# State space: the outputs of a turn turned batch by batch in the next turn, vectors spread by groups; attention: norms with two scalars, sums straight from PSUM

**Profile.** One profiled execution on the slowest core, in us unless ns is written; L12 is line 12 of the kernel. 1 busy time (PEld: TensorE's weight loads), 2 busy tenths in 40 slices (PEclk: granted clock), 3 DMA queues, 4 the chain that ended last, 5 costly groups with the idle time before them and its releaser, 6 DMA issues. The chain is left out here.

```text
span 3238.6 us, 55004 instructions
## 1 busy us (share of the span) xinstructions
PE 2840.4 (88%) x20256; PEld 2088.7 (64%) x20256; DVE 1784.8 (55%) x3600; ACT 1553.6 (48%) x2715; POOL 1693.8 (52%) x1974
## 2 busy tenths in 40 slices
PE   5999999999999998589998369898989869689998
PEld 2455445555555455379997258687877858579997
DVE  1557667666667667434443544655647347434443
ACT  3666656656566664144543244343526235344543
POOL 5566666666666663167776702020202037667775
PEclk9999999999999998789999579999999979789999
DMA  4741111111110101054542541414233068454542
GB/s 141 216 132 34 34 34 34 34 34 34 34 34 34 34 27 51 22 188 143 182 142 94 195 141 26 159 46 139 67 116 90 16 215 274 158 189 140 183 141 91
DMA packets 216868, 331.45 MB, mean 102 GB/s; under 512 B 37207, under 2 KB 125401, under 8 KB 215120
## 3 DMA queue, kind: packets, MB, share of 16 engines
q1 hardware_dynamic: 195920, 274.18, 27.6%
q0 software_dynamic: 16384, 45.99, 3.7%
q10 hardware_dynamic: 4352, 8.39, 0.7%
HBM read 206.70 MB, written 126.44 MB: 103 GB/s over the span
## 5 line engine op out<-in xcount | busy, mean ns | idle before, releaser
L399 POOL TENSOR_SCALAR a_e<-a_e 128x512 f32<-128x512 f32 x640 | 402.1, 628 | 114.3 <-ACT a_e L714 64.1
L714 ACT ACTIVATE a_e<-a_ps 128x512 f32<-128x512 f32 x640 | 330.2, 604 | 264.6 <-PE a_ps L506 264.3
L934 DVE TENSOR_TENSOR a_weight<-a_ps,keep 128x512 int32<-128x512 int32 x640 | 396.8, 683 | 87.4 <-PE a_ps L531 87.4
L1140 PE MATMUL e_ps<-e_w_halves,e_hT 128*128 128x256 f32 x3072 | 376.2, 284 | 0.0
L1140 PEld LDWEIGHTS e_ps<-e_w_halves,e_hT 128*128 128x128 f32 x3072 | 370.6, 192 | 0.2
L1125 PE MATMUL e_ps<-e_rowsT,e_w_halves 128*128 128x512 f32 x1536 | 358.7, 393 | 4.2 <-DVE e_rowsT L1173 4.2
L708 ACT ACTIVATE a_weight<-a_weight 128x2048 f32<-128x2048 f32 x160 | 305.4, 1909 | 110.2 <-DVE a_weight L934 110.2
L1160 ACT ACTIVATE e_ps<-e_ps,e_b 128x512 f32<-128x512 f32 x256 | 169.5, 662 | 371.2 <-PE e_ps L1125 357.8
L1125 PEld LDWEIGHTS e_ps<-e_rowsT,e_w_halves 128*128 128x128 f32 x1536 | 289.4, 190 | 64.0 <-issue 5.0
L1446 POOL TENSOR_TENSOR s_tbd<-s_qv,head_of 128x2048 f32<-128x2048 f32 x8 | 32.2, 4049 | 540.5 <-ACT s_qv L1678 540.5
L1179 DVE TENSOR_TENSOR e_hT<-e_ps,e_hT 128x512 fp32r<-128x512 f32 x256 | 177.0, 692 | 213.1 <-ACT e_hT L1162 213.1
(11 more groups left out here) (245 smaller groups left out, 5475.2 us busy)
## 6 DMA issues: line engine op xcount, KB each, us to landing
e_w<-in_w SPq DMA_DIRECT2D x64, 1024.0 KB, 10.6
rows<-a_row SPq DMA_DIRECT2D x8, 4128.0 KB, 30.8
e_rows<-rows SPq DMA_DIRECT2D x32, 1032.0 KB, 5.0
s_hb<-hT SPq DMA_DIRECT2D x64, 512.0 KB, 4.0
yT<-s_yts SPq DMA_DIRECT2D x64, 256.0 KB, 2.0
o_yT<-yT SPq DMA_DIRECT2D x16, 1024.0 KB, 6.6
a_x<-in_x SPq DMA_DIRECT2D x16, 512.0 KB, 5.1
a_xres<-in_x SPq DMA_DIRECT2D x16, 512.0 KB
```

The source lines that it names most:

```text
L399: pool.tensor_scalar(unit, unit, HIGH, LOW, ALU.min, ALU.max).then_inc(clip_step, 1)
L714: act.activation(e_ring[:, G % E_RING, r, :], ps[:, unit_no["E", n, g, r] % BANKS, :], ACT.Exp, scale=0.25).then_inc(exp_done, 1)
L934: dve.tensor_tensor(w_ring[:, G % W_RING, r, :].bitcast(I32), ps[:, unit_no["W", n, g, r] % BANKS, :].bitcast(I32), keep[:, KEEP[g % 5], : ...
L1140: last = pe.matmul(ps[:, 6 + t % 2, 0:D], hT[:, a, j, t * P:(t + 1) * P], w2_halves[:, b, j, :], start=((a, b, j) == terms[0]), stop=((a, ...
```

**Old kernel.**

| what | value |
|---|---|
| time, median of 3 | 3238.53 us |
| the profiled execution | 3240.27 us, its span 3238.6 us |
| busy share of the span | PE 88%, PEld 64%, DVE 55%, POOL 52%, ACT 48% |
| mean granted clock of TensorE | 0.931 |
| attention, 0 to 1194 us | PE busy 1106.27 us, POOL 782.75, DVE 763.68, ACT 707.63; clock 0.98 |
| front of the second turn, 2057 to 2135 us | PE busy 67.95 us, DVE 63.91, ACT 48.48 |
| the 16 us behind it, 2135 to 2151 us | PE busy 12.37 us, DVE 14.04, POOL 15.70; clock 0.79 |
| its rest, 2151 to 2235 us | PE busy 80.02 us, DVE 25.42, POOL 6.68; clock 1.00 |

**Task.**

```python
x = x + attn_a(layernorm(x), w_qkv, w_ky, w_proj)   # x: 16 x 512 x 256, 16 heads of 16
x = x + ffn(layernorm(x), Wg, bg, W1, b1, W2, b2)   # 16 experts, top 1, capacity 512, hidden 1024
x = x + attn_b(layernorm(x), ...)                   # the state space
x = x + ffn(layernorm(x), ...)                      # the same experts again

def attn_a(x):                                      # q, k, v, k_y: projections of x, split in heads
    L, L_y = q @ k.T / 4, q @ k_y.T / 4
    agg = sum(exp(clip(L_y, -15, 15)) * mask) + 1e-6
    w = softplus(log(|L| + 1e-6) - log(agg + 1e-6)) * mask
    return (w / (sum(w) + 1e-6) @ v) @ w_proj.T

def attn_b(x):                                      # d_in 512 channels, state 16
    u = conv4(rmsnorm(x) * norm_w @ Win + b_in) + conv_b       # causal, one filter per channel
    h_t = h_(t-1) @ A[d] + u_t[d] * B[d];  y_t[d] = h_t . C[d]  # for each channel d
    return y @ Wout + b_out + x
```

**Change tried.** In the state space the VectorE loop over turns is written out. The output transposes of turn q-1 are issued in turn q, each in front of the taps of the same batch; only the last turn's come in a block at the end. SyncE's stores of turn q-1 go between the loads of turn q's rows. GpSimd spreads the vectors in six groups, each behind the squaring of its own group, and the turning matmuls wait group by group.

In attention the two normalisations use an operation with two scalars per partition. The sum of the two parts of the output is formed by VectorE reading PSUM instead of a copy to `av` followed by a GpSimd addition. The turning of the normalised rows, the logits and the places come one step later.

```diff
# attention
-            64: (("zT", 0, "DVE"), ("zT", 1, "DVE")), 65: (("logits", 0, "DVE"),), 68: (("place", 0, "DVE"),)}
+            65: (("zT", 0, "DVE"), ("zT", 1, "DVE")), 66: (("logits", 0, "DVE"),), 69: (("place", 0, "DVE"),)}
...
-                    if at == 44:
-                        was_read(pool, "cum", n, 3)
-                        was_read(pool, "back", n, 3)
-                        a = t1[:, n % 2, :, :, :].rearrange("p t h d -> p (t h d)")
-                        pool.tensor_tensor(a, a, av[:, :, :, :].rearrange("p t h d -> p (t h d)"), ALU.add)\
-                            .then_inc(t2_ready, 1)
...
-                    last = dve.scalar_tensor_tensor(out=x_in[:, t, :], in0=x_in[:, t, :], scalar=mv[:, t, 0:1],
-                                                    in1=rstd[:, t:t + 1].broadcast_to([P, D]),
-                                                    op0=ALU.subtract, op1=ALU.mult)
+                    last = dve.tensor_scalar(x_in[:, t, :], x_in[:, t, :], mv[:, t, 0:1], rstd[:, t:t + 1],
+                                             ALU.subtract, ALU.mult)
...
-                    last = dve.scalar_tensor_tensor(out=row[:, n % 2, t, 0:D], in0=row[:, n % 2, t, D:2 * D],
-                                                    scalar=zmv[:, t, 0:1], in1=zrstd[:, t:t + 1].broadcast_to([P, D]),
-                                                    op0=ALU.subtract, op1=ALU.mult)
+                    last = dve.tensor_scalar(row[:, n % 2, t, 0:D], row[:, n % 2, t, D:2 * D], zmv[:, t, 0:1],
+                                             zrstd[:, t:t + 1], ALU.subtract, ALU.mult)
...
-                    after(dve, t2_ready, n)
+                    if i == 0:
+                        was_read(dve, "cum", n, 3)
                     filled(dve, kind, n, i)
                     k, e = i // 2, i % 2
-                    dve.tensor_copy(av[:, :, k * HPC:(k + 1) * HPC, :].rearrange("p t (r e) d -> p t e r d", e=2)[:, :, e],
-                                    src.rearrange("p (t r m) -> p t r m", t=TILES, r=ROWG)[:, :, :, 0:HD + 1])\
-                       .then_inc(dve_read, 1)
+                    part = t1[:, n % 2, :, k * HPC:(k + 1) * HPC, :].rearrange("p t (r e) d -> p t e r d", e=2)[:, :, e]
+                    dve.tensor_tensor(part, src.rearrange("p (t r m) -> p t r m", t=TILES, r=ROWG)[:, :, :, 0:HD + 1],
+                                      part, ALU.add).then_inc(dve_read, 1)
# state space, SyncE
-                one = bass.ds(q, 1)
+                one = slice(q, q + 1)
...
                 for b in range(2, BATCH):
                     sp.wait_ge(proj_full, START + BATCH * q + b - 1)
                     rows_of(b)
+                    if q:
+                        store(q - 1, b - 2)
+                if q:
+                    store(q - 1, BATCH - 2)
+                    store(q - 1, BATCH - 1)
...
-                for b in range(BATCH):
-                    sp.wait_ge(yt_ready, START + BATCH * q + b + 1)
-                    sp.dma_start(yT_d[bass.ds(q, 1), :, b * SEQ:(b + 1) * SEQ].rearrange("a p n -> p (a n)"),
-                                 yts[:, b % YB, :]).then_inc(y_stored[b % YB], 16)
# GpSimd
-                wait_read(pool, q, ("Q", 4, len(groups) - 1))
-                for j in range(2):
-                    last = spread(pool, tbd[:, j::2, :], qv[:, :, 0:CHUNK], head_of[:, GRP * j:GRP * (j + 1)])
-                last.then_inc(v_spread, 1)
+                for g, some in enumerate(groups):
+                    wait_read(pool, q, ("Q", 4, g))
+                    if g == 0:
+                        pool.wait_ge(dve_read, START + ND * q)
+                        pool.wait_ge(act_read, START + NA * q)
+                    a, z = some[0], some[-1] + 1
+                    for j in range(2):
+                        last = spread(pool, tbd[:, 2 * a + j:2 * z:2, :], qv[:, a:z, 0:CHUNK],
+                                      head_of[:, GRP * j:GRP * (j + 1)])
+                    last.then_inc(v_spread, 1)
# TensorE
-                pe.wait_ge(v_spread, START + q + 1)
                 for n in range(8):
+                    pe.wait_ge(v_spread, START + len(groups) * q + (2 * n + 1) // 3 + 1)
# VectorE
-            with dve.Fori(0, QC) as q:
+            def transposed(q, b):
+                dve.wait_ge(y_stored[b % YB], START + 16 * (BATCH // YB) * q + 16 * (b // YB))
+                dve.transpose(yts[:, b % YB, :].rearrange("p (c t) -> p c t", t=CHUNK),
+                              ut[:, :, :, b].rearrange("p i c -> p c i")).then_inc(yt_ready, 1)
+
+            for q in range(QC):
...
                 for b in range(BATCH):
+                    if q:
+                        transposed(q - 1, b)
...
                     dve.wait_ge(conv_step, START + (KW - 1) * (BATCH * q + b + 1))
+                    if q:
+                        dve.wait_ge(yt_ready, START + BATCH * (q - 1) + b + 1)
...
-                for b in range(BATCH):
-                    dve.wait_ge(y_stored[b % YB], START + 16 * (BATCH // YB) * q + 16 * (b // YB))
-                    dve.transpose(yts[:, b % YB, :].rearrange("p (c t) -> p c t", t=CHUNK),
-                                  ut[:, :, :, b].rearrange("p i c -> p c i")).then_inc(yt_ready, 1)
-                dve.wait_ge(yt_ready, START + BATCH * (q + 1))
+            for b in range(BATCH):
+                transposed(QC - 1, b)
+            dve.wait_ge(yt_ready, START + BATCH * QC)
```

More of the change, by code:

```diff
@@ L221, in attention @@
         v_sum = sb("a_v_sum", [P, 2, HEADS, HD + 1])
-        av = sb("a_av", [P, TILES, HEADS, HD + 1])
         t1 = sb("a_t1", [P, 2, TILES, HEADS, HD + 1])
@@ L282, in attention @@
         ln_done = sem("ln_done")
-        t2_ready = sem("t2_ready")
         norm_step = sem("norm_step")
@@ L468, in _ @@
                         pool.tensor_tensor(zrstd[:, :], zveps[:, :], c["power"][:, :], ALU.pow).then_inc(zrstd_ready, 1)
-                    if at == 66:
+                    if at == 67:
                         count_earlier(n)
@@ L730, in _ @@
                            .then_inc(shift_ready, 1)
-                    if s - WIN * n == 66:
+                    if s - WIN * n == 67:
                         act.wait_ge(below_ready, START + n + 1)
@@ L912, in divide @@
             def divide(n):
-                dve.wait_ge(t2_ready, START + n + 1)
+                was_read(dve, "back", n, 3)
                 dve.tensor_scalar(den[:, :, :], t1[:, n % 2, :, :, HD], EPS, None, ALU.add).then_inc(norm_step, 1)
@@ L1473, in rows_of, with store, turn @@
                 sp.dma_start(hb[:, b % 2], hT_d[:, :, b * SEQ:(b + 1) * SEQ]).then_inc(hb_loaded[b % 2], 16)
-            def turn(q, last):
+            def store(q, b):
+                sp.wait_ge(yt_ready, START + BATCH * q + b + 1)
+                sp.dma_start(yT_d[q:q + 1, :, b * SEQ:(b + 1) * SEQ].rearrange("a p n -> p (a n)"),
+                             yts[:, b % YB, :]).then_inc(y_stored[b % YB], 16)
+            def turn(q):
                 for b in range(2, BATCH):
@@ L1487, in turn @@
                     sp.dma_start(tc_rev[CHUNK * g:CHUNK * (g + 1)], src).then_inc(tc_loaded, 16)
-                if not last:
+                if q < QC - 1:
                     sp.wait_ge(ring_full, START + NU * q + number[("X", 3, 7)] + 1)
@@ L1502, in _ @@
                 rows_of(b)
-            with sp.Fori(0, QC - 1) as q:
-                turn(q, False)
-            turn(QC - 1, True)
+            for q in range(QC):
+                turn(q)
+            for b in range(BATCH):
+                store(QC - 1, b)
             for u in range(YB):
```

**Effect.** Change in run time: -2.5%.

The changed kernel takes 3157.64 us (median of 4 runs, 3155.74 to 3159.59) against 3238.75 us for the kernel before on the same measure: 0.9751 of it, 95% interval 0.9734 to 0.9768. That is 81 us less, where 50 were forecast, and outside the range of 3166 to 3214.

A forecast was written before the change was run, and what follows sets the result against it. The prediction took the matmul queue to bound the state space except at turn boundaries, with VectorE then pacing by a little, and TensorE to pace attention. State space -32 us and attention -18 us made -50 us: 3188 us, range 3166 to 3214.

The forecast's parts named there:

- the step that failed: Attention, paced by TensorE: cheaper norms, a later turn and the moved sum together were to give -18 us.
- the wait for the normalised rows: Attention: TensorE waited 23.0 us in 12 batches, 1.9 us each; cheaper norms and a later turn remove most.
- moving GpSimd's sum: Attention: helps the 19.2 us that TensorE waits behind GpSimd's masks only a little.
- the next queue: Attention: some of the gain would meet another queue, so only -18 us was taken.
- The state space: The stage with transposes spread over the next turn and vectors spread in pieces: -32 us in sum.
- the output transposes spread over the batches of the next turn: State space: VectorE paces at about 4.4 us a batch; about 10 us gained at each of three boundaries, 30 us.
- the vectors spread by groups: State space: turning matmuls freed about 2.4 us sooner in the first turn, hardly anything added in later ones.
- rows that queue behind the sixteen stores: State space, turn boundary: TensorE, after idling 8.98 us, also had to wait for these rows; no separate size given.
- Taps wait for GpSimd: State space, later turns: three taps took 10.67 us instead of 2.33 while GpSimd spread, so earlier vectors hardly add.
- The forecast's strongest case against a gain: GpSimd's pieces hold the taps, fronts end as late, attention stays matmul-bound, longer code costs: 3246 us; chance of slower 0.03.

**Why the time fell by 81 us where 50 were forecast.**

**Attention gave 49.7 us, not 18: this is the step that failed.** The forecast took the wait for the normalised rows, 23.0 us in 12 batches, most of it as gain, and said that moving GpSimd's sum would help only a little; it expected that some of the gain would meet the next queue, and took 18 us. The main cause of the measured outcome is these two together, the rows' wait cured (29 to 36 us) and the sum taken off GpSimd (14 to 20 us), by runs that undid or made them one by one and by the start of the normalisation behind attention and the experts (2 us there are noise):

| norms | steps | sum | start of that stage |
|---|---|---|---|
| old | old | old (before) | 1794.2 us |
| old | old | new | 1780.6 us |
| new | old | new | 1757.4 us |
| old | new | new | 1746.0 us |
| new | new | old | 1764.9 us |
| new | new | new (the change) | 1744.5 us |

*The rows' wait.* With the new sum, the norms alone give 23.2 us (1780.6 to 1757.4), the later steps alone 34.6 (to 1746.0), both 36.1. They cure the same wait, so they don't add: undoing the norms alone costs 1.5 us, undoing the steps alone 12.9. Why is 36 more than the 23.0 us of waits that the forecast read? Its row stops at 1190 us and has 12 waits; over all sixteen batches it was about 43.9 us in the kernel before, of which 13.7 stay, in the last three batches. Smaller waits went with it. With the sum alone changed, the run from which the 36 us are counted, TensorE waited from 113 to 1243 us 24.0 us for the rows, 6.8 before the turning of the heads and 5.1 before the projection; in the changed kernel these are gone from the steady part, and a new wait of 6.5 us for VectorE's copies of the turned rows has come. The clock adds about 4 us, from three low stretches in that run and none in the changed kernel. These make about 33 of the 36 us (an estimate from the rows); the rest lies mostly behind the steady part and is not divided.

*The clock.* In 8 batches of the kernel before the granted clock fell to 0.50 for 3.4 us behind the wait; a batch with such a stretch took 78.94 us and one without 77.68, so about 10 of attention's 49.7 us were the clock's: about 4 of them lie in the 36, the others in what the sum alone gave. The changed kernel has none of these stretches. The forecast had a price for the wait and none for what follows a wait.

*GpSimd's sum.* The forecast let GpSimd's time count only a little, and a share of 66% of attention (782.75 of 1194 us) does look like that of an engine off the path. But in ten of a batch's twenty steps GpSimd goes from one step's clips and masks to the next with gaps of 0.1 us and a single one of 1 us, and the sums on TensorE need them. With GpSimd's addition put back alone the kernel took 3180.83 us, 23 more than the changed one, 20.4 of them in attention. With an addition of 2.03 us (the real one took 2.54) in its place that nobody waits for it took 3168.04 us, 10.4 more, and 14.3 in attention by its trace. So about half of the cost or more is GpSimd's time, and the rest at most the copies and the chain through the sum. On the kernel before, where the rows' wait remained, the forecast was nearer: taking the sum away gave 14 us (ratio 0.9959, 0.9945 to 0.9973), about half of it with stretches of low clock that this run did not have, and 6.0 us of the wait behind the masks (8.9 to 2.9). With the rows' wait cured, the sum makes that wait 16.6 us instead of 2.5. A likely reading, which no run tests by itself, is that GpSimd catches up while TensorE waits for the rows, so that more of its time counts once that wait is gone.

**The state space gave 32.4 us, and 32 were forecast; the total was right, its shares were not, and that they cancelled was luck.** The forecast said that the output transposes spread over the batches of the next turn make VectorE the pacer by a little and give about 10 us at each of three boundaries, and that the vectors spread by groups give 2.4 us in the first turn and hardly anything later. The first mechanism held. VectorE has no gap left in the later fronts, batches go at 4.2 us where 4.4 were forecast, and a turn went from 175.8 us to 166.9, 8.9 less. But with the groups put back and the transposes kept batch by batch, a turn took 164.0 us, 11.8 less than before, the stage 691.4 us, 36.8 less, and the kernel 3153.28 us, no slower than the changed one. So the transposes are worth 12 us a boundary, and suffice for all of it; beside them the groups give 3.3 to 5.6 us in the first turn and cost 1.5 to 3 us in each later one. With the transposes put back in a block and the groups kept, the stage took 706.6 us, 21.6 less than before; of that about 0.5 us a turn, at its start, can be the loops written out. So the spread by groups is a substitute for the transposes, not an addition. The reason is in the trace: once VectorE is last, TensorE waits 4.90 us in front of the states, and the low clock behind that wait makes them 16.89 us long instead of 14.08; with the spread in one piece the wait of 3.17 us and the low clock fall on the shorter turning matmuls (5.95 us instead of 4.31). The forecast also had TensorE wait for rows that queue behind the sixteen stores; that wait was 0.24 us at the first boundary.

**Taps wait for GpSimd.** The forecast counted on this, and it holds: three took 8.67 us in the changed kernel, while GpSimd spread, where 2.3 are usual. The single records show it: two of the three ended 0.55 us after an operation of GpSimd's ended (2076.05 after 2075.50, 2080.05 after 2079.50 us), and the third, beside an idle GpSimd, took 0.75 us. The Trainium skill, SBUF — State Buffer, section "SBUF: two separate sides", says that a VectorE operation with two SBUF inputs and a GpSimd operation that reads SBUF take turns on a shared pair of ports, each holding it for a whole instruction; these records agree.

**The forecast's strongest case against a gain**, in which GpSimd's pieces hold the taps until the fronts end as late as before and attention stays bound by its matmuls, failed on both halves. The pieces did hold the taps (3.19, 3.59 and 2.71 us for three in three batches), yet the states of the second turn began 79.5 us after its first output transpose (2002.62 to 2082.14), where in the kernel before they began 91.2 us after it (2057.41 to 2148.59) and with the block put back 87.1. And attention had 37 us of idle TensorE to give (PE busy 1104.96 of 1173 us in the steady part before, 1098.59 of 1130 after).

**What to carry to other kernels.**

An engine with a middling share over a stage can hold up half of it: look for the part of a period in which it has no gap, and count what is taken from it there. A row of waits that ends before the stage does leaves out the batches that run out, so read it to the end. Two edits that cured one wait were here worth little more than the larger of them (23.2 and 34.6 us alone, 36.1 together), and the undo of either alone understated both (12.9 and 1.5 us), so undo such edits together or do each alone. When TensorE waits, price what runs behind the wait at the clock of the rows there, and if the wait can't be removed, let it fall in front of the shorter work.

**What the runs showed of the hardware.**

A TensorE wait of 1.9 us in an otherwise nearly full stream was followed by 3.4 us at a granted clock of 0.50 in 8 of the thirteen batches of the kernel before that had this wait, and not in the other five; with the sum alone changed, waits of 1.8 us were followed by it three times of thirteen, and with only the steps undone, waits of 1.5 us never. A batch lost about 1.3 us to such a stretch, less than the 1.7 us that half the speed for 3.4 us would take. VectorE's normalisation with two scalars, 128x256 from SBUF to SBUF, took 408 ns (median) in the stage behind the experts and 579 and 664 ns on average in attention, where the form with a broadcast tensor took 720 and 742. The shortest of either form in attention took 396 and 470 ns, and the same two-scalar form of the input took 735 ns on average with the idle addition on GpSimd, so the averages depend on what GpSimd does at that time as well as on the form.
